# Self-attention's value product by pairs of heads, a scaling in one product, and a search with three candidates a round

### What is the reference?

```python
# self-attention: 16 heads of 128; keys and values are one latent k
k = x @ W_lat + b_lat
att = softmax(causal((x @ W_d + b_d) @ k.T * scale))
x = x + concat_heads(att @ k) @ W_proj + b_proj
# cross-attention: 16 heads over 256 context rows
attn = softmax(masked(scores)); out = (attn @ v) @ W_o
# mixture: 7 experts, top 2 a token, capacity 4096 // 7 = 585 tokens an expert
aff = sigmoid(flat_x @ gate_w + expert_bias)
score = where(in_top_2, aff, -1.0).T
_, sel_idx = top_k(score, capacity)      # the 585 best tokens of each expert
y = shared_ffn(flat_x) + scatter_add(routed_ffn(flat_x[sel_idx]) * w)
```

### What does the change do?

Self-attention keeps the transposed probabilities and the mixed rows of two heads side by side, so `mixed` runs once for a pair, with 512 and 256 columns, and its splits on ScalarE and VectorE too. The loop starts one step later in the pipeline: two more queries, scores and transposes lie ahead of it and at its end. GpSimd's bias additions (two a batch) wait for the scalings of heads 8 and 9. In cross-attention one product with a broadcast reciprocal replaces two scalings by a column. The search takes two bits a round with three candidates: 15 rounds in 5 batches instead of 30 in 10.

```diff
-        pt = parts("pt", [P, PK])
-        y = parts("y", [P, S])
+        pt = parts("pt", [P, 3, 2, P])
+        y = parts("y", [P, ST, 2, P])
...
             with v.Fori(0, B) as i:
                 val = Values(v, i)
-                unit, now, nxt = Unit(val), Batch(val, 0), Batch(val, 1)
-                masked(unit, 1)
-                probs_t(unit, 0)
-                query(unit, 2, 2)
-                normalize(unit, 1)
-                mixed(unit, 0)
-                for h in range(1, H - 2):
-                    query(unit, h + 2, h + 2)
-                    probs_t(unit, h)
-                    masked(unit, h + 1)
-                    if h == NORM_AT:
+                unit, pair, now, nxt = Unit(val), Pair(val), Batch(val, 0), Batch(val, 1)
+
+                def norm_piece(h):
+                    if 0 <= h - NORM_AT < LayerNorm.PIECES:
+                        return next_norm.piece(h - NORM_AT)
+
+                mixed(pair, 0)
+                next_norm, last = None, None
+                for j in range(1, H // 2 - 1):
+                    a, b = 2 * j, 2 * j + 1
+                    query(unit, a + 2, a + 2)
+                    probs_t(unit, a)
+                    masked(unit, b)
+                    if a == NORM_AT - 1:
                         next_norm = norm(nxt)
-                    if 0 <= h - NORM_AT < LayerNorm.PIECES:
-                        last = next_norm.piece(h - NORM_AT)
-                    normalize(unit, h + 1)
-                    mixed(unit, h)
+                    last = norm_piece(a) or last
+                    normalize(unit, b)
+                    query(unit, b + 2, b + 2)
+                    probs_t(unit, b)
+                    masked(unit, a + 2)
+                    last = norm_piece(b) or last
+                    normalize(unit, a + 2)
+                    mixed(pair, j)
                 last.then_inc(xn_ready, 1)
...
         @block.gpsimd
         def _(g):
@@ -496,9 +536,11 @@
                 split_lo(g, n)
             g.wait_ge(const_in, 80)
             with g.Fori(0, B) as i:
-                now = Batch(Values(g, i), 0)
+                val = Values(g, i)
+                unit, now = Unit(val), Batch(val, 0)
                 g.wait_ge(res_in, now.done(16, 16))
                 for t in range(ST):
+                    g.wait_ge(p_norm, unit.done(BIAS_AT + t))
                     last = g.tensor_tensor(res[:, t, :], res[:, t, :], bp[:], ALU.add)
                 last.then_inc(res_biased, 1)
...
-            def mixed(unit, h):
-                pe.wait_ge(y_lo, unit.done(h - 1))
-                pe.wait_ge(pt_lo, unit.done(h))
-                product(pe, y_ps[:, 0:S], [w[:, 0, :] for w in kn], [w[:, 0:S] for w in pt], True, False)
-                product(pe, y_ps[:, P:S], [w[:, 1, :] for w in kn], [w[:, S:PK] for w in pt], False,
-                        True).then_inc(y_mm, 1)
-
-            def projected(unit, h):
-                pe.wait_ge(y_lo, unit.done(h))
-                for t in range(ST):
-                    last = product(pe, o_ps[t][:], [w[:, t * P:(t + 1) * P] for w in y], [w[:, h, :] for w in wp],
+            def mixed(pair, unit, j):
+                pe.wait_ge(y_lo, pair.done(j - 1))
+                pe.wait_ge(pt_lo, unit.done(2 * j + 1))
+                product(pe, y_ps[:], [w[:, 0, :] for w in kn],
+                        [w[:, 0:ST, :, :].rearrange("p c h q -> p (c h q)") for w in pt], True, False)
+                product(pe, y_ps[:, S:2 * S], [w[:, 1, :] for w in kn],
+                        [w[:, ST, :, :].rearrange("p h q -> p (h q)") for w in pt], False, True).then_inc(y_mm, 1)
+
+            def projected(pair, h, tiles):
+                pe.wait_ge(y_lo, pair.done(h // 2))
+                for t in tiles:
+                    last = product(pe, o_ps[t][:], [w[:, t, h % 2, :] for w in y], [w[:, h, :] for w in wp],
                                    h == 0, h == H - 1)
-                last.then_inc(o_mm, 1)
+                if tiles[-1] == ST - 1:
+                    last.then_inc(o_mm, 1)
 
...
             with pe.Fori(0, B) as i:
                 val = Values(pe, i)
-                unit, now, nxt = Unit(val), Batch(val, 0), Batch(val, 1)
-                scores(unit, 1)
-                probs_t(unit, 0)
-                query(unit, 2, 2)
+                unit, pair, now, nxt = Unit(val), Pair(val), Batch(val, 0), Batch(val, 1)
                 pe.wait_ge(kn_ready, now.done(1, 1))
-                mixed(unit, 0)
-                for h in range(1, H - 2):
-                    query(unit, h + 2, h + 2)
-                    probs_t(unit, h)
-                    scores(unit, h + 1)
-                    if h == 1:
+                mixed(pair, unit, 0)
+                for j in range(1, H // 2 - 1):
+                    a, b = 2 * j, 2 * j + 1
+                    query(unit, a + 2, a + 2)
+                    probs_t(unit, a)
+                    scores(unit, b)
+                    if j == 1:
                         pe.wait_ge(out_ready, now.done(1, SEED))
-                    projected(unit, h - 1)
-                    mixed(unit, h)
+                    projected(pair, a - 2, both)
+                    projected(pair, b - 2, both[:1])
+                    query(unit, b + 2, b + 2)
+                    probs_t(unit, b)
+                    scores(unit, a + 2)
+                    projected(pair, b - 2, both[1:])
+                    mixed(pair, unit, j)
                 pe.wait_ge(q_lo, unit.done(H - 1))
                 transposed_norm(nxt)
+                scores(unit, H - 1)
                 probs_t(unit, H - 2)
-                scores(unit, H - 1)
-                projected(unit, H - 3)
-                mixed(unit, H - 2)
+                projected(pair, H - 4, both)
                 latent(nxt)
+                query(unit, H, 0)
                 probs_t(unit, H - 1)
-                query(unit, H, 0)
-                projected(unit, H - 2)
-                mixed(unit, H - 1)
+                projected(pair, H - 3, both)
+                mixed(pair, unit, H // 2 - 1)
                 pe.wait_ge(k_lo, nxt.done(1, 1))
                 scores(unit, H)
                 query(unit, H + 1, 1)
-                projected(unit, H - 1)
+                projected(pair, H - 2, both[:1])
                 latent_rows(nxt)
+                scores(unit, H + 1)
+                projected(pair, H - 2, both[1:])
+                projected(pair, H - 1, both[:1])
+                query(unit, H + 2, 2)
+                probs_t(unit, H)
+                query(unit, H + 3, 3)
+                probs_t(unit, H + 1)
+                scores(unit, H + 2)
+                projected(pair, H - 1, both[1:])
...
-                    for t in range(ST):
-                        last = v.tensor_scalar(pr[n][:, t, :], pr[n][:, t, :], rinv[n][:, t:t + 1], None, ALU.mult)
-                    last.then_inc(p_norm, 1)
+                    inv = rinv[n][:].rearrange("p (t o) -> p t o", o=1).to_broadcast([P, ST, S])
+                    v.tensor_tensor(pr[n][:], pr[n][:], inv, ALU.mult).then_inc(p_norm, 1)
...
-    STEPS, LINKS = 30, 5
-    PER = 3
-    SEARCHED = STEPS // PER
+    BITS, DIGIT, LINKS = 30, 2, 6
+    TRIED = 2 ** DIGIT - 1
+    ROUNDS, PER = BITS // DIGIT, 3
+    SEARCHED = ROUNDS // PER
...
             def try_bit(val, k):
 
                 v.wait_ge(search, val(PER * LINKS, k * LINKS + SEED))
-                v.tensor_tensor(used(over), used(score), wide(cand[:].bitcast(F32)), ALU.is_ge).then_inc(search, 1)
+                for n in range(TRIED):
+                    last = v.tensor_tensor(used(over3[:, n, :, :]), used(score), wide(cand[:, n, :].bitcast(F32)),
+                                           ALU.is_ge)
+                last.then_inc(search, 1)
                 v.wait_ge(search, val(PER * LINKS, k * LINKS + 1 + SEED))
-                v.tensor_reduce(cnt[:, 0:E], used(over).rearrange("p t e -> p e t"), AX.X, ALU.add).then_inc(counted, 1)
+                v.tensor_reduce(cnt3[:], over3[:].rearrange("p k t e -> p k e t"), AX.X, ALU.add).then_inc(counted, 1)
 
             def take_bit(val, k):
 
                 at_link = lambda n: val(PER * LINKS, k * LINKS + n + SEED)
                 v.wait_ge(total_mm, val(PER, k + 1))
-                v.scalar_tensor_tensor(add[:], count_ps[:, 0:EP], CAP - 0.5, bit[:], ALU.is_gt, ALU.mult).then_inc(
-                    search, 1)
+                v.scalar_tensor_tensor(passed[:].rearrange("p k e -> p (k e)"), count_ps[:, 0:TRIED * EP], CAP - 0.5,
+                                       bits[:].rearrange("p k e -> p (k e)"), ALU.is_gt, ALU.mult).then_inc(search, 1)
                 v.wait_ge(search, at_link(2))
+                v.tensor_reduce(add[:], passed[:].rearrange("p k e -> p e k"), AX.X, ALU.max).then_inc(search, 1)
+                v.tensor_scalar(bits[:], bits[:], DIGIT, None, ALU.logical_shift_right).then_inc(search, 1)
+                v.wait_ge(search, at_link(4))
```

(156 more changed lines are left out.)

1 line of the change is left out of this document (removed).

### What did one profiled run look like?

The page is one execution under the profiler, slowest core; times in us unless marked ns, Lnnn a source line. Parts: engine busy times, 40 slices in busy tenths (PEclk is TensorE's granted clock), DMA queues, the critical chain, the costliest instruction groups (busy, mean ns, idle before and its releaser), DMA issues. The chain is left out here.

```text
span 3281.4 us, 62083 instructions
## 1 busy us (share of the span) xinstructions
PE 3052.9 (93%) x20634; PEld 2770.8 (84%) x20634; DVE 2227.6 (68%) x7001; ACT 1647.4 (50%) x4457; POOL 653.0 (20%) x738
## 2 busy tenths in 40 slices
PE   5999999999999996799999999999999996898498
PEld 5999999999999994788888888888888885887497
DVE  5666666666666664788888888888888886575133
ACT  4454554554545553455555555555555553342154
POOL 1000000000000000323232323233223330003466
PEclk8999999999999998899999999999999996598699
DMA  3000000010000004000000000000000005112366
GB/s 132 20 19 19 19 19 19 19 38 19 19 19 19 19 19 150 20 26 26 26 26 26 26 26 26 18 20 26 26 26 21 17 26 204 53 51 88 140 162 153
DMA packets 87521, 149.70 MB, mean 46 GB/s; under 512 B 10510, under 2 KB 24462, under 8 KB 86976
## 3 DMA queue, kind: packets, MB, share of 16 engines
q1 hardware_dynamic: 77328, 132.38, 11.5%
q0 software_dynamic: 10160, 16.93, 2.4%
HBM read 97.88 MB, written 60.70 MB: 48 GB/s over the span
## 5 line engine op out<-in xcount | busy, mean ns | idle before, releaser
L927 ACT ACTIVATE b_pr<-b_pr,b_top 128x256 f32<-128x256 f32 x518 | 259.6, 502 | 266.5 <-DVE b_top L1067 266.1
L502 POOL TENSOR_TENSOR a_res<-a_res,a_bp 128x512 f32<-128x512 f32 x32 | 40.7, 1293 | 1113.3 <-DMA a_res<-in_x 1113.3
L1211 POOL TENSOR_TENSOR b_qp_lo<-b_qplain,b_qp_hi 128x256 fp32r<-128x256 f32 x130 | 95.5, 735 | 830.2 <-ACT b_qplain L909 830.2
L1078 DVE TENSOR_SCALAR b_pr<-b_pr,b_rinv 128x256 f32<-128x256 f32 x518 | 252.6, 529 | 9.1
L336 ACT ACTIVATE a_pr<-a_pr,a_top 128x128 f32<-128x128 f32 x257 | 103.4, 402 | 290.4 <-DVE a_top L422 290.4
L1067 DVE CUSTOM_DVE_ANT_0 b_pr<-b_s_ps,b_mask 128x256 f32<-128x256 f32 x518 | 198.0, 419 | 69.2 <-PE b_s_ps L1320 68.2
L933 ACT ACTIVATE b_pt_hi<-b_t_ps 128x512 fp32r<-128x512 f32 x258 | 154.0, 597 | 151.7 <-PE b_t_ps L1330 151.7
L103 PE MATMUL b_o_ps<-b_wvo_hi,b_z_hi 128*128 128x512 f32 x512 | 210.5, 411 | 0.0
L1083 DVE TENSOR_TENSOR b_pt_lo<-b_t_ps,b_pt_hi 128x512 fp32r<-128x512 f32 x258 | 178.3, 691 | 38.7 <-ACT b_pt_hi L933 31.5
L105 PE MATMUL a_o_ps<-a_wp_hi,a_y_lo 128*128 128x512 f32 x512 | 202.5, 395 | 0.0
L105 PE MATMUL b_o_ps<-b_wvo_hi,b_z_lo 128*128 128x512 f32 x512 | 202.2, 395 | 0.0
(11 more groups left out here) (374 smaller groups left out, 11313.4 us busy)
## 6 DMA issues: line engine op xcount, KB each, us to landing
e_xin<-xg SPq DMA_DIRECT2D x8, 1300.0 KB, 9.8
b_xin<-x SPq DMA_DIRECT2D x18, 512.0 KB, 3.9
b_ctr<-in_ctx_t SPq DMA_DIRECT2D x18, 512.0 KB, 4.7
xg<-s_zeros SPq DMA_DIRECT2D x7, 1300.0 KB, 15.8
a_xin<-in_x SPq DMA_DIRECT2D x17, 512.0 KB, 3.3
a_res<-in_x SPq DMA_DIRECT2D x16, 512.0 KB, 4.0
x<-a_res SPq DMA_DIRECT2D x16, 512.0 KB, 2.7
b_res<-x SPq DMA_DIRECT2D x16, 512.0 KB, 3.6
```

The costliest lines, as they stand in the source:

```text
L927: last = act.activation(pr[n][:, t, :], pr[n][:, t, :], ACT.Exp, bias=top[n][:, t:t + 1], scale=-1.0, accum_out=rsum[n][:, t:t + 1])
L1078: last = v.tensor_scalar(pr[n][:, t, :], pr[n][:, t, :], rinv[n][:, t:t + 1], None, ALU.mult)
L1211: g.tensor_tensor(qp[1][:], qplain[:], qp[0][:].bitcast(F32), ALU.subtract).then_inc(qp_lo, 1)
```

### How long did it take before?

| what | before |
|---|---|
| time, median of 3 runs (lowest to highest) | 3281.06 us (3279.49 to 3281.6) |
| the profiled execution's own time, and its span | 3283.17 us, 3281.4 us |
| TensorE matmuls busy | 3052.9 us (93%) |
| VectorE / ScalarE / GpSimd busy | 2227.6 us (68%) / 1647.4 us (50%) / 653.0 us (20%) |
| self-attention, 300 to 1100 us: TensorE, VectorE busy | 797.96 us, 508.53 us of 800 us |
| cross-attention, 1500 to 2700 us: TensorE, VectorE busy | 1177.74 us, 981.52 us of 1200 us |
| cross-attention's scaling, 256 columns, two to a head | 530 ns each |
| a product of tensors on VectorE over 512 columns, one source in PSUM | 691 ns each |

### What did the forecast say?

The prediction took TensorE to bound both attentions, with VectorE busy 16.48 of 20 us in the search. Savings of 19 + 15 + 17 = 51 us gave 3230 us, 8 times in 10 between 3204 and 3256 us.

### Faster or slower?

The edit saved 0.93% of the run time.

The changed kernel took 3249.69 us (median of 4 runs, 3246.34 to 3250.81), the kernel before 3280.27 us in the same comparison. The ratio is 0.9907, with a 95% interval of 0.9896 to 0.9919: 31 us faster, where 51 us were forecast.

The account below looks back on a forecast made before the run.

Parts of the forecast that it names:

- 19 us from self-attention: Self-attention: 27 us from wider matmuls over 128 pairs, less lost overlap and about 5 us of work taken ahead.
- 15 us from cross-attention: Cross-attention: most of TensorE's 18.0 us of waits for scaled probabilities goes; with the rest of the stage 15 us.
- 17 us from the search: Search: 28 us of standstill and a little clock come back, less some 12 us for longer rounds; net 17 us.
- a gain of 0.21 us a pair of heads: Self-attention's product of probabilities and keys: 1.05 us a pair instead of 1.26 us, 27 us over 128 pairs.
- Work taken ahead: Self-attention: work taken ahead runs once for a batch that does not exist, costing about 5 us.
- The loss of overlap: Self-attention: next pair's transposes have about 3.15 us after their scores instead of 3.4 us, costing part of the gain.
- one product of tensors ends sooner than two scalings, so most of that wait goes: Cross-attention: TensorE's recorded waits for scaled probabilities, 18.0 us in 1200 us, mostly vanish.
- the longer rounds: Search: a three-comparison round costs about 1.4 us more, 2 to 3 us for each of five batches, some 12 us.
- The other term: Before the routed experts: routing starts some five batches sooner, so TensorE's 28 us standstill during GpSimd's scatter comes back.
- The forecast's way to the other side: Self-attention: TensorE waits 0.75 us in 128 pairs for the second head's split probabilities, adding 96 us, near 3326 us.

### Why the forecast had the direction and the range, and where its sum failed

The forecast was 51 us: 19 us from self-attention, 15 us from cross-attention, 17 us from the search. Measured were 31 us, by the stages of the traces 23.6 us, nothing (2.3 us lost) and 9.3 us. The main cause of the outcome is self-attention's product by pairs: that stage is 23.6 us shorter, and with the product alone done head by head again, order and buffers by pairs kept, self-attention ended 37.3 us later (1334.6 instead of 1297.3 us) and the kernel took 3284.48 us, all of the gain lost (some 17 of the 37.3 us are what narrow matmuls cost more from the new buffers than from the old ones). The rest of the forecast fell short because one wait in cross-attention only changed its place, and because the longer search rounds gave back two thirds of the standstill they removed.

**Self-attention: the mechanism was right, but the sum came near by misses that offset each other.** The forecast took three matmuls of 512 columns at twice the 0.35 us of three of 256 columns, 0.70 us, and counted a gain of 0.21 us a pair of heads. They took 0.77 us: the product of a pair went from 1.26 to 1.12 us, 0.14 us less. Batches nevertheless came 1.89 us closer (the 15 intervals between the batches' first output additions and the stage's last ones: 1258.0 - 125.8 = 1132.2 us before, 1233.2 - 129.4 = 1103.8 us after, 28.4 us over 15), which is 0.24 us a pair. The difference stands in a term that the forecast put at nothing, the matmuls around the product. TensorE's timeline before, a query behind a narrow product (its first matmul, and the transposes behind it):

```profile
631.38 0.33 PE L103 MATMUL a_q_ps<-a_xt_hi,a_wd_hi 128*128 128x256 f32 x1
...
632.85 0.49 PE L554 MATMUL a_t_ps<-a_ident,a_pr 128*128 128x128 f32 x3
```

The same after, where the new order puts every other query behind a projection:

```profile
602.42 0.28 PE L103 MATMUL a_x_ps<-a_xt_hi,a_wd_hi 128*128 128x256 f32 x1
...
603.80 0.49 PE L596 MATMUL a_t_ps<-a_ident,a_pr 128*128 128x128 f32 x3
```

A query went from 1.47 to 1.38 us there, and to 1.42 us (608.14 - 606.72) behind a wide product: 0.14 us a pair together. The projection just ahead of the wide product takes 0.78 us (605.60 - 604.82) instead of 0.70 us (639.78 - 639.08), 0.08 us a pair back. With the product's 0.14 us that makes 0.20 of the 0.24 us; the rest is not split up here, and why these queries run faster no run shows. Work taken ahead was forecast at 5 us; the first output came 3.6 us later, and 1.2 us more was lost at the end. The loss of overlap, set at some 3 us, did not come: TensorE was busy 800.00 of 800 us in the loop, so the transposes never waited. That 19 us came near 23.6 us is in part luck.

**Cross-attention: the step "one product of tensors ends sooner than two scalings, so most of that wait goes" failed.** The product did end sooner where it mattered, 0.69 us instead of 1.68 us in the odd heads, and VectorE was busy 937 instead of 982 us in 1200 us. But the 1.68 us were not the scalings' own cost: two scalings took 0.62 us in the even heads, less than the product's 0.69 us. They were long where GpSimd's rotation sum ran at the same time; the mean of 530 ns each mixes 0.35 us alone and 0.93 us beside that sum. The product of tensors turned the loser round: GpSimd's sum went from 741 to 1183 ns on average, ScalarE's and VectorE's next steps came later, and TensorE's wait for scaled probabilities (18.0, now 13.8 us in 1200 us) grew again one product further on, from 1.4 to 19.0 us. The Trainium skill's page SBUF — State Buffer, section Who interferes with whom, states that a VectorE instruction with two inputs in SBUF contends with a GpSimd instruction that reads SBUF. The trace agrees: a sum of only 64 columns took 322 ns by itself and 831 ns beside the product. Two runs bear the account out. With the sum cut to those 64 columns (three quarters of the rotated query rows left out), the moved wait fell from 18.5 to 6.9 us and the one for scaled probabilities from 14.7 to 3.9 us (both counted from 1400 us on), and cross-attention took 1384.6 instead of 1417.2 us; the old scalings with that short sum were not run. With the old scalings back, at a place in the program where VectorE does not stand still at the loop's end, the kernel took 3245.90 us and cross-attention 1418.7 us, and the changed kernel beside it 3243.49 us and 1419.1 us: the product alone is worth nothing that can be told from zero. One thing stays open: TensorE's recorded idle time rose by 11.5 us in 1200 us (busy 1177.74, now 1166.25 us), while the stage grew by 2.3 us only.

**Search: the mechanism was right, one term was mis-sized.** The forecast gave the longer rounds 2 to 3 us a batch, some 12 us: 1.4 us a round, in part hidden in VectorE's slack. TensorE's batches with a search came 15.2 us apart (three products' starts, 2854.86 to 2885.34 us, two batches) instead of 10.8 us: 4.4 us. Two groups of VectorE's timeline after show it, the three comparisons and the reduction of a round:

```profile
2862.20 0.99 DVE L1769 TENSOR_TENSOR s_over<-s_score,s_cand 128x224 f32<-128x224 f32 x3 [0.31 <-DVE s_cand L1787]
2863.23 1.52 DVE L1773 TENSOR_REDUCE s_cnt<-s_over 128x24 f32<-128x768 f32 x1
```

A round of before had 0.39 and about 0.6 us there, so these two alone cost 1.5 us more, already above the 1.4 us that the forecast gave a whole round. Windows over eight searching batches before, over four after, and over a part of one of the four (length, busy TensorE, its weight loads, VectorE, ScalarE, GpSimd, then clock, DMA share, GB/s):

```profile
2870.60:2956.80 86.20, 84.53 (x595) 75.08 (x594) 66.90 (x210) 39.37 (x64) 0.00 (x0) 1.00 0.13 49
```

```profile
2845.80:2906.80 61.00, 47.55 (x295) 41.88 (x293) 54.42 (x141) 18.62 (x31) 0.00 (x0) 0.92 0.09 35
...
2866.00:2869.00 3.00, 3.00 (x16) 3.00 (x15) 2.96 (x6) 0.39 (x1) 0.00 (x0) 0.50 0.00 0
```

VectorE was busy 8.4 us a batch (66.90 / 8), then 13.6 us (54.42 / 4): 5.2 us more, some 1.75 us a round. Its idle time shrank only from 2.4 to 1.6 us a batch. So the round was longer than forecast, and the slack hid 0.8 us of it. What the forecast missed in the slack is that the matmul which adds up the counts stands in TensorE's order between the expert's matmuls, as TensorE's timeline after shows:

```profile
2864.81 0.40 PE L1922 MATMUL s_ps_count<-s_cnt,s_ones 128*128 128x24 f32 x2 [1.75 <-DVE s_cnt L1773]
...
2875.27 0.40 PE L1922 MATMUL s_ps_count<-s_cnt,s_ones 128*128 128x24 f32 x2 [1.70 <-DVE s_cnt L1773]
```

So most of VectorE's excess goes straight into TensorE's time. TensorE's clock has a part in it too: in the five searching batches it fell three times to the lower level, 1.2 GHz, for some 3.4 us, each time about 1 us after such a wait of 1.7 us, and matmuls of 256 columns then started 0.21 instead of 0.12 us apart. An estimate from these numbers is 16 matmuls of 0.09 us more, 1.4 us each time and at most 4.3 us in all; how much of it was hidden is open. The five batches cost 22 us more, five later ones without any search come every 10.2 us instead of 10.8 us, 3 us less; the loop took 18.4 us more. The other term was right: the standstill under the scatter, forecast at 28 us, fell by 27.7 us. With the search of one candidate put back alone the kernel took 3256.32 us, and from the first matmul of that loop to the routed experts' first load it took 228.0 us instead of 218.8 us: the search is worth 9.2 us and not 17 us.

**The forecast's way to the other side**, a wait for split probabilities in every pair of self-attention worth 96 us, did not come: TensorE had no recorded idle time between 300 and 1100 us.

GpSimd's bias additions, timed by the scalings, were not run by themselves. Each took 1280 ns instead of 1293 ns on average, there are two a batch, and TensorE waited for nothing in that stretch, so the trace gives them no part in the 31 us; what they would do without their new waits is open.

### What carries over to other kernels?

Before counting an instruction's length as a saving, look for what runs beside it: two scalings that take 0.62 us alone and 1.68 us beside another engine's work are a sign of a contest, and another form may only hand the loss to the other engine. When a wait shrinks and the time does not, look at the next wait of the same engine: in an engine that works in order, work that is not needed yet can stand ahead of work that is. When matmuls are widened or moved, look at the pace of their neighbours too: here a query of 1.47 us became one of 1.38 us when the new order put another product ahead of it. When work is moved out of a bound loop's slack, price it by the loop's slower engine, and by the small matmuls that tie the two engines together.

### What was not expected of the hardware?

**A loop's place in the program can cost 2.4 us a round.** With cross-attention's scalings put back alone, VectorE stood still once a batch at the end of its loop, 35.2 us in 14 rounds between 1420 and 2690 us; cross-attention took 1454.4 us and the kernel 3282.46 us. With that loop moved by 30 instructions and nothing else changed, the standstill was gone, and they took 1418.7 us and 3245.90 us. A round of the loop has 268 of VectorE's instructions with the scalings and 252 with the product. The Trainium skill's page Runtime: NRT & Kernel Launch, section Instruction fetch mechanics, states that a taken branch whose target lies outside the current two-page window has to fetch that page first. The trace fits that, by the place of the standstill and by its end when the loop was moved; which pages were resident no run here shows. The kernel before has the same loop of 268 instructions without a standstill; what lies ahead of the loop in VectorE's program differs by self-attention's new code alone. So the product is worth nothing against the kernel before, yet without it the new code would have put the loop at a place where cross-attention takes 37 us longer (1454.4 instead of 1417.2 us).

**An unchanged stretch scatters by 12 us.** The norms and gate logits between cross-attention and the shared expert's loop run at the lower level of the clock, 1.2 GHz, for most of the time, and the same code took 122.0 us in the profiled execution of the kernel before and 110.3 us in that of the changed kernel with its wide product done head by head; the changed kernel itself took 116.0 and 110.8 us in two executions (windows, columns as above, the clock third from the end):

```profile
2735.80:2857.80 122.00, 83.77 (x393) 82.65 (x392) 69.80 (x252) 42.30 (x54) 0.00 (x0) 0.51 0.47 164
```

```profile
2753.60:2863.90 110.30, 68.58 (x393) 67.37 (x392) 69.81 (x252) 41.44 (x53) 0.00 (x0) 0.59 0.52 182
```

Their counts of instructions are the same but for one of ScalarE, and the mean granted clock differs, 0.51 and 0.59. Differences of some us between kernels are therefore read here from their own stage's span, not from the whole time.
